# Row-wise gathers in two of four graph layers, with coalesced edge loads and half of the node features parked in DRAM

**Profile.** The page is one execution under the profiler, slowest core; times in us unless marked ns, Lnnn a source line. Parts: engine busy times, 40 slices in busy tenths (PEclk is TensorE's granted clock), DMA queues, the critical chain, the costliest instruction groups (busy, mean ns, idle before and its releaser), DMA issues. The chain is left out here.

```text
span 6580.1 us, 113728 instructions
## 1 busy us (share of the span) xinstructions
PE 4451.8 (68%) x21582; PEld 3403.9 (52%) x21583; DVE 3511.6 (53%) x11197; ACT 1918.0 (29%) x5540; POOL 3778.7 (57%) x3395
## 2 busy tenths in 40 slices
PE   1888888888345555656777777777765666666667
PEld 1666666666234444444565656565554444444445
DVE  5655555555443232332655655555565555656555
ACT  2322222222122222222322222222243333333333
POOL 2888888888356666665255555555515454555443
PEclk9555555555577777777889888888886667777667
DMA  4666665666434454444244444444412222222222
GB/s 135 101 90 93 89 93 92 90 92 90 95 112 152 155 156 152 154 154 148 97 138 139 140 136 138 136 141 134 137 55 39 37 38 37 37 38 37 37 38 44
DMA packets 822279, 660.17 MB, mean 100 GB/s; under 512 B 444329, under 2 KB 711251, under 8 KB 820826
## 3 DMA queue, kind: packets, MB, share of 16 engines
q0 software_dynamic: 214432, 287.62, 22.0%
q1 hardware_dynamic: 607674, 370.53, 20.3%
q10 hardware_dynamic: 96, 1.20, 0.1%
HBM read 464.78 MB, written 225.68 MB: 105 GB/s over the span
## 5 line engine op out<-in xcount | busy, mean ns | idle before, releaser
L670 POOL DMA_INDIRECT G<-table,src_it x2496 | 2417.5, 969 | 2121.0 <-issue 651.1
L1388 DVE TENSOR_TENSOR big<-psum,big 128x129 f32 (+2 forms) x2496 | 823.6, 330 | 1225.0 <-remote 596.0
L642 POOL DMA_INDIRECT sums<-work,idx x832 | 1284.1, 1543 | 318.4 <-issue 179.2
L800 PE MATMUL psum<-work 128*128 128x128 f32 x1664 | 631.0, 482 | 192.8 <-DVE work L1435 115.0
L887 PE MATMUL psum<-big,oh 128*128 128x256 f32 x1664 | 643.7, 554 | 8.2 <-ACT big L1091 3.5
L1037 ACT ACTIVATE work<-psum,work 128x128 f32<-128x128 f32 x832 | 305.4, 367 | 1066.4 <-PE psum L792 667.4
L800 PEld LDWEIGHTS psum<-work 128*128 128x128 f32 x1664 | 414.0, 308 | 384.0 <-DVE work L1435 243.5
L747 PE MATMUL psum<-We,work 64*128 64x256 f32 x1664 | 347.0, 552 | 375.1 <-ACT work L1016 295.0
L1375 DVE TENSOR_TENSOR oh<-iota,rel_it 128x512 f32<-128x512 f32 x625 | 438.5, 702 | 298.5 <-remote 143.5
L792 PE MATMUL psum<-big,work 128*128 x1664 | 586.1, 455 | 0.0
L887 PEld LDWEIGHTS psum<-big,oh 128*128 128x128 f32 x1664 | 444.7, 280 | 134.0 <-issue 41.8
(11 more groups left out here) (230 smaller groups left out, 7709.9 us busy)
## 6 DMA issues: line engine op xcount, KB each, us to landing
e_pre<-work SPq DMA_DIRECT2D x208, 512.0 KB
work<-e_pre SPq DMA_DIRECT2D x208, 512.0 KB
G<-e_src SPq DMA_DIRECT2D x832, 64.0 KB
G<-table,src_it POOLq DMA_INDIRECT x2496
work<-e_a SPq DMA_DIRECT2D x832, 32.0 KB
e_a<-in_edge_attr_dram SPq DMA_DIRECT2D x51, 488.0 KB
sums<-work,idx POOLq DMA_INDIRECT x832
work<-e_a SPq DMA_DIRECT2D x832, 4.0 KB
```

The source lines that it names most:

```text
L642: pool.indirect_dma_start(sums[k % COPIES], bass.IndirectOffsetOnAxis(ap=idx[:, k:k + 1], axis=0), z_out[:, k, :], None, compute_op=ALU.ad ...
L670: pool.indirect_dma_start(G[:, k, 0:wid], None, tab, bass.IndirectOffsetOnAxis(ap=src_it[:, n:n + 1], axis=0)).then_inc(quad_in[k // 4], 16)
L800: t.matmul(bank[4 + s % 2][:, 0:P], same[:, s % 4, :], scaled[:, s % 4, :], start=True, stop=True).then_inc(ph["sum_done"], 1)
L1388: v.tensor_tensor(to, ps, to, ALU.add).then_inc(EDGE[layer]["acc_done"], 1)
```

**Starting point.**

| | us |
|---|---|
| median of 3 runs (6579.94 to 6586.99) | 6580.35 |
| profiled execution | 6581.73 |
| span of the profiled execution | 6580.1 |
| PE / DVE / POOL busy | 4451.8 / 3511.6 / 3778.7 |
| ACT busy | 1918.0 |

**Task.**

```python
h = relu(layernorm(x)); x = x + L0(h)   # weighted sum of h[src] per dst, W0, batch norm, relu
h = relu(layernorm(x)); x = x + L1(h)   # below
h = relu(layernorm(x)); x = x + L2(h)   # edge MLP with gates, mean per dst
h = relu(layernorm(x)); x = x + L3(h)   # below

# L1
messages   = relu(h @ W_msg.T + b_msg)
aggregated = segment_sum(messages[src], dst)
out        = relu(aggregated @ W_upd.T + b_upd) + h

# L3: w0..w3 are four column blocks of a small MLP of edge_attr_8, es/ev are edge_attr_4
se, ve   = s[src], v[src]                       # 32 and 3 x 32 features
mid_s    = [w0 * se * es,  w3 * sum_i(ve_i * ev_i) / sqrt(3)]
mid_v    = [(w1 * se) * ev,  (w2 * es) * ve]
out      = linear(segment_sum([mid_s, mid_v], dst) / 4)
```

**Change tried.** Layers 1 and 3 gather each *row* once (782 instead of 832 gathers) and keep the rows in longer rings. One-hots, aggregation and sums still run over items and pick their row out of the ring by a register.

- Setup builds a second list of sources, `row_cols`, in row order: two more POOL loads, one more conversion, seven more transposes and copies. It rests in DRAM and is fetched into `src_row` before layers 1 and 3.
- Layer 1: the ring `G1` has 128 rows of 129 numbers in `big`. PE loads 16 row numbers every four quads and takes row number modulo 128 as the slot.
- Layer 3: loads, products, scaling and gathers go by 196 quads of rows; one DMA now loads four rows of an attribute. The messages lie in a ring of 64 rows (`RING3`) that overlays the end of `X`. So blocks 22 to 49 of `X` (`KEEP` = 22) go to DRAM (`x_keep`) before the stage and come back after it. The small tiles move from `big` to `work`, the sums from the first to the second half of `big`'s used part.
- `row_steps` is the new loop: 16 unrolled steps, a loop over whole turns, and the rest unrolled. The predicates `row` and `item` say whether a step has row work and item work; after the 196th row quad only item work is left.

```diff
+ROWS4 = (ROWS + 3) // 4
+RING1, RING3 = 128, 64
+KEEP = (NBT * (D + L3W) - RING3 * L3W) // D
...
+        msg3 = x_and_big[:, KEEP * D:NBT * (D + L3W)].rearrange("p (r f) -> p r f", f=L3W)
+        G1 = big[:, NBT * 129:NBT * 129 + RING1 * 129].rearrange("p (r f) -> p r f", f=129)
...
+        def row_steps(eng, turn, depth, top, body):
+            for q in range(16):
+                if q % 4 == 0:
+                    top(4 * q)
+                body(q, q, lambda lag: q >= lag, lambda lag: q >= lag)
+            whole = ROWS4 // turn * turn
+            with eng.Fori(16, whole, turn) as q:
+                for k in range(turn):
+                    if k % 4 == 0:
+                        top(q * 4 + 4 * k)
+                    body(q + k, k, lambda lag: True, lambda lag: True)
+            for q in range(whole, depth):
+                if q % 4 == 0:
+                    top(4 * q)
+                body(q, q % 16, lambda lag: q - lag < ROWS4, lambda lag: q - lag < QUADS)
...
             def load_small_rows():
-                def top(item):
-                    sp.load(regs, row_row[0:1, bass.ds(item + LEAD, RING)])
-                    for j in range(4):
-                        r = sp.snap(regs[k % 4 * 4 + j], min_val=0, max_val=ROWS - 1)
-                        sp.dma_start(a8q[:, k, j, :], e_a8[bass.ds(r * P, P), :]).then_inc(attr3[k], 16)
-                        sp.dma_start(a4q[:, k, j, :], e_a4[bass.ds(r * P, P), :]).then_inc(attr3[k], 16)
-                quad_steps(sp, 0, top, body, 8)
+                    for to, of in ((a8q, e_a8), (a4q, e_a4)):
+                        sp.dma_start(to[:, k % 8, 0:n, :], of[at_rows, :].rearrange("(j p) f -> p j f", p=P)).then_inc(attr3[k % 8], 16)
+                row_steps(sp, 16, ROWS4, lambda item: None, body)
...
                 if layer == 3:
                     load_fc()
+                    sp.dma_start(x_keep, X[:, KEEP:NBT, :]).then_inc(kept, 16)
+                    sp.dma_start(src_row, row_cols).then_inc(kept, 16)
+                    sp.wait_ge(kept, 64)
+                if layer == 1:
+                    sp.dma_start(src_row, row_cols).then_inc(kept, 16)
+                    sp.wait_ge(kept, 32)
...
                 if layer == 3:
+                    sp.dma_start(X[:, KEEP:NBT, :], x_keep).then_inc(kept, 16)
...
-                for n in range(ITEMS):
-                    k = n % RING
-                    if k % 4 == 0 and n >= RING:
+                for n in range(ITEMS if layer == 2 else ROWS):
+                    k = n % ring
+                    if n % 4 == 0 and n >= RING:
                         pool.wait_ge(freed, n // 4 - 3)
...
             def edges1():
-                            mm = t.matmul(bank[2 * o + j // 2][:, j % 2 * wid:(j % 2 + 1) * wid], oh[:, n, :], G[:, n, 0:wid], start=True, stop=True)
+                            slot = pe.snap(regs[k % 4 * 4 + j], min_val=0, max_val=ROWS - 1) % RING1
+                            mm = t.matmul(bank[2 * o + j // 2][:, j % 2 * wid:(j % 2 + 1) * wid], oh[:, (k - 1) % 4 * 4 + j, :],
+                                          at(G1, slot), start=True, stop=True)
...
             def edges3():
-                                          msg3[:, k % 4, j, :], start=True, stop=True)
+                                          at(msg3, slot), start=True, stop=True)
```

More of the change, by code:

```diff
@@ L203, in gnn_layers @@
         attr_in = [sem(f"attr_in{k}") for k in range(RING)]
-        quad_in, QUAD_BEFORE = [sem(f"quad_in{k}") for k in range(4)], [None] + [64 * (QUADS // 4) * q for q in range(3)]
+        quad_in, QUAD_BEFORE = [sem(f"quad_in{k}") for k in range(4)], [None, 4 * [0]] + [
+            [64 * (QUADS // 4) * q + 16 * sum(min(4, ROWS - 4 * g) for g in range(k, ROWS4, 4)) for k in range(4)] for q in range(2)]
         e_out, e_back = [sem(f"e_out{k}") for k in range(2)], [sem(f"e_back{k}") for k in range(2)]
@@ L660, in _ @@
                 if layer == 3:
-                    g.memset(spare3[:, 0:512], 0.0).then_inc(fc_zero, 1)
-                g.memset(big[:, 0:NBT * wid], 0.0)
+                    g.memset(fc_both, 0.0).then_inc(fc_zero, 1)
+                g.memset(flat3(acc[layer]), 0.0)
+                if layer == 1:
+                    g.memset(G1[:, :, 128:129], 1.0)
                 barrier(pool)
@@ L665, in _ @@
                 freed = EDGE[layer][(None, "agg_done", "eg_done", "prod_done")[layer]]
-                for n in range(ITEMS):
-                    k = n % RING
-                    if k % 4 == 0 and n >= RING:
+                ring = RING1 if layer == 1 else RING
+                for n in range(ITEMS if layer == 2 else ROWS):
+                    k = n % ring
+                    if n % 4 == 0 and n >= RING:
                         pool.wait_ge(freed, n // 4 - 3)
-                    pool.indirect_dma_start(G[:, k, 0:wid], None, tab,
-                                            bass.IndirectOffsetOnAxis(ap=src_it[:, n:n + 1], axis=0)).then_inc(quad_in[k // 4], 16)
+                    to, of = (G1[:, k, 0:D] if layer == 1 else G[:, k, 0:wid]), (src_it if layer == 2 else src_row)
+                    pool.indirect_dma_start(to, None, tab,
+                                            bass.IndirectOffsetOnAxis(ap=of[:, n:n + 1], axis=0)).then_inc(quad_in[n // 4 % 4], 16)
                 barrier(pool)
@@ L687, in _ @@
             mm.then_inc(meta_T, 1)
-            m_f = big[:, 3 * META:6 * META]
+            m_f = big[:, 3 * META:7 * META]
             pe.wait_ge(meta_rel, 1)
-            for q in range(3 * CHUNKS):
+            for q in range(4 * CHUNKS):
                 b = q % 6
@@ L737, in edges1, with top, body @@
                 ph, wid = EDGE[1], acc[1].shape[2]
-                def body(q, k, live):
+                regs = [pe.alloc_register(f"grow_{k}") for k in range(RING)]
+                def top(item):
+                    pe.load(regs, row_row[0:1, bass.ds(item + (LEAD - 4), RING)])
+                def body(q, k, row, live):
                     if live(1):
@@ L759, in body @@
                         o = (k - 1) % 2
-                        pe.wait_ge(quad_in[(k - 1) % 4], QUAD_BEFORE[1] + landed(64, 4, q, k, 1))
+                        if row(1):
+                            short = 16 * (4 - LAST4) if isinstance(q, int) and q == ROWS4 else 0
+                            pe.wait_ge(quad_in[(k - 1) % 4], landed(64, 4, q, k % 4, 1) - short)
                         if live(1 + 2):
@@ L862, in edges3, with top, body @@
                 pe.wait_ge(fc_ready, 1)
-                def body(q, k, live):
-                    if live(1):
-                        if live(2):
+                regs = [pe.alloc_register(f"mrow_{k}") for k in range(RING)]
+                def top(item):
+                    pe.load(regs, row_row[0:1, bass.ds(item + (LEAD - 16), RING)])
+                def body(q, k, row, item):
+                    if row(1):
+                        if row(2):
                             pe.wait_ge(ph["hid_done"], q - 1)
@@ L899, in body @@
                         mm.then_inc(ph["w_done"], 1)
-                quad_steps(pe, 4, lambda item: None, body, 8)
+                row_steps(pe, 16, QUADS + 4, top, body)
                 barrier(pe)
@@ L1090, in body @@
                         for j in range(4):
-                            last = a.activation(msg3[:, o % 4, j, 0:P], pr3[:, o % 2, j, 0, :, :].rearrange("p t f -> p (t f)"),
+                            last = a.activation(msg3[:, o % 16 * 4 + j, 0:P], pr3[:, o % 2, j, 0, :, :].rearrange("p t f -> p (t f)"),
                                                 ACT.Copy, scale=a4q[:, o % 8, j, 0:1])
                         last.then_inc(ph["es_done"], 1)
-                quad_steps(act, 3, lambda item: None, body, 8)
+                row_steps(act, 16, ROWS4 + 3, lambda item: None, body)
                 barrier(act)
@@ L1524, in top, with body @@
                     dve.load(regs, blk_row[0:1, bass.ds(item + (LEAD - 20), RING)])
-                def body(q, k, live):
+                def body(q, k, row, item):
                     def add(j):
                         add_item(3, regs[k % 4 * 4 + j], bank[4 + (k - 1) % 2 * 2 + j // 2][:, j % 2 * 256:j % 2 * 256 + 256],
-                                 4 * q - 20 + j if live(6) or j else None)
+                                 4 * q - 20 + j if item(6) or j else None)
                     o = k - 3
```

143 lines of the change are left out of this document (81 added, 62 removed).

**Outcome.** The edit saved 3.2% of the run time.

| | us |
|---|---|
| before, median of 4 runs (6579.94 to 6586.99) | 6583.02 |
| after, median of 4 runs (6362.82 to 6379.55) | 6369.64 |
| after, span of the profiled execution | 6370.4 |
| forecast (range) | 6024.0 (5962 to 6225) |

The ratio is 0.9678, 95% interval 0.9664 to 0.9693. The change is faster, by 213 us instead of 557, and the time lies above the range.

The account below looks back on a forecast made before the run. SP's small edge loads, slowed by POOL's gathers, were taken to bound layers 1 and 3. From 6581.7 us: -543 (layer 3) - 21 (layer 1) + 4 (setup) + 2 (parking X, row numbers) = 6024 us, range 5962 to 6225.

Parts of the forecast that it names:

- The price of the loads: Layer 3: SP pays by the DMA, so two coalesced loads cost 2 x 1.69 = 3.4 us a quad beside gathers.
- By the piece, in full: Rival, layer 3: coalescing brings nothing, a row quad stays at 7.67 us, kernel 6506 us; chance 0.11.
- by the piece, half: Rival, layer 3: SP pays by the piece beside gathers, less in POOL's pauses; 5.7 us a quad, 6122 us; chance 0.19.
- What is late next: Layer 3 after the loads: POOL 4.99, DVE 4.90 us a quad, buffered by four ring slots; 5.2 us taken.
- The other terms of layer 3: Layer 3 besides row quads: 9 us pipeline filling, 37 us for twelve item quads, 9 us before the node update.
- signs of being wrong that were named: SP's lines staying in the chain, DVE or PE without pauses over 5.7 us a quad, layer 1 over 1255 us.
- PE slow: Rival, layer 3: clock stays at 0.50, PE needs 6.9 us a quad, kernel 6356 us; chance 0.05.
- Over 0.8 in layer 3: Sign of being right: PE's granted clock in layer 3 rises over 0.8, from 0.72 before.
- Layer 1: 196 quads stay at 5.96 us, twelve without gathers take 4.24 us each; 21 us gained.
- SP's five transfers: Layer 1: four loads and one store a quad on SP set its pace of 5.96 us.
- the prediction's circle: Layers 1 and 3: POOL waits for DVE, DVE for PE, PE for SP, whose issue pace depends on POOL.
- Around the layers: Setup adds about 4 us; saving and restoring X and fetching row numbers are mostly hidden, 2 us showing.

Follow-up runs that it names:

- e4: Changed kernel, layer 3's loop issuing no attribute loads and products reading a constant tile instead of gathered rows; 6373.29 us, 6.83 us per quad.
- e16: Changed kernel with layer 3's two attribute loads per quad cut into eight again; 6367.40 us, ratio 0.9877 to the kernel before, 7.39 us per quad.
- e14: Changed kernel gathering only two of each four rows in layer 1, layer 3 as changed; 5900.31 us, layer 3 at 6.74 us per quad.
- e3: Changed kernel with layer 3's aggregation matmuls 32 columns wide instead of 256; 6388.17 us, 6.88 us per quad.
- e5: Changed kernel gathering only two of each four rows in layer 3; 5929.06 us, 5.11 us per quad.
- e6: Changed kernel gathering three of each four rows in layer 3; 5939.99 us, 5.17 us per quad.
- e8: Changed kernel gathering two of each four rows in layer 3, POOL filling unused SBUF in place of each other gather; 5940.27 us, 5.13 us per quad.
- e18: Changed kernel with a 310-column fill on POOL behind every gather of layers 2 and 3; 5994.98 us, ratio 0.9294 to the kernel before.
- e2: Changed kernel plus four unused matmuls on PE in every row step of layer 3; 6424.05 us beside 6594.53 of before, 7.06 us per quad.
- e9: The changed kernel itself run once more, unmodified, beside the kernel before; ratio 0.9683.
- e11: Changed kernel with a 400-column fill on POOL behind every gather of layer 3, gathers 1.56 us apart; 92 us faster than e9.
- e1: Changed kernel with layer 3's aggregation, sums and one-hots one loop step later; 6397.17 us, ratio 0.9696 to the kernel before.
- e12: Changed kernel with a 640-column fill on POOL behind every second gather of layer 3; 6242.8 us, 127 us faster than e9.

**Why the prediction was wrong.**

*The price of the loads: right.* Two DMAs a quad cost nothing at the pace that the kernel now has (e4). SP takes 3.6 us for them beside gathers, where 2 x 1.69 = 3.4 was put. Eight cost 0.65 us per quad more (e16 against e14), with the same pieces. "By the piece, in full" (6506 us) and "by the piece, half" (6122 us) fall: SP's lines are gone from the chain, and PE does not wait for loads. The Trainium skill, page "DMA: Bandwidth & Descriptors", section "Why small descriptors are slow", was brought up for the former. It charges the descriptors of a transfer. Here the packets hardly fell, from 8 x 144 to 2 x 528 a quad by the traces of before and of e3, and joining DMAs still saved time; so the saving is not what that section charges.

*What is late next: the step that failed.* "I take 5.2 us" named POOL, DVE and PE by their busy time and let ring slots buffer them. What it left out is that the engines are not independent: POOL's gathers, 1.25 us apart, hold back PE's updates. Two quads cost 8 x 1.25 us of gathers, 1.8 us until the updates are let through and 1.8 us of products before POOL is released: 13.6, measured 13.7. The difference, 196 x (6.85 - 5.2) = 323 us, is nearly the whole miss of 346. The other terms of layer 3 hold: 10.7 us to the first product (9 forecast) and 43 us from the last product to the last sums (46).

As a pace of DVE and PE alone 5.2 us was good: e5, e6 and e8, in which POOL gathers less, run at 5.11 to 5.17. That e6's layer 3 lasts 1108 us, just the forecast's 1069 and 39 us of node update, is partly luck, since it has three gathers of four and ran in a faster group. No run that gathers all rows reaches that pace; the best, spaced, is 6.05 (e18). Of the signs of being wrong that were named none came: neither SP's lines in the chain, nor DVE or PE without pauses, nor a longer layer 1.

*The hint was there.* SP's step of 1.69 us beside gathers and 0.54 us in their pause was seen to hang on POOL, but read as a price of SP's loads alone. The gathers slow PE's updates too, and both effects go when the gathers are spaced. That the two have one cause is likely, but not shown. And the trace before has "remote" waits in the same layer (here from 4880 us to the end), which I passed over (104 of 250 PE updates in 600 us of it are late):

```profile
DVE big L1388 <- remote: 171.0, 45, 5.1
```

*PE slow (6356 us)* is nearest to the time and still wrong: with the clock at 0.84 (e2) or at 0.50 throughout (e3) the pace is 7.06 and 6.88 us, hardly another. That its 6.9 us a quad meets the measured 6.85 is luck. "Over 0.8 in layer 3" was wrong for the forecast, but the clock was 0.84 to 0.86 there in e5, e6 and e8, which run at its pace.

*Layer 1: the size right* (-23.5 us against -21), by the twelve quads without gathers: the time from layer 1's last gather to layer 2's first grew by 46.8 us, 3.9 us for each of them, where 4.24 was put. That SP's five transfers set the rest whatever POOL does is refuted (e14); whether the gathers act through SP, as in the prediction's circle, or through PE's updates is open. Its 516-byte slots cost nothing that shows: 5.97 us per quad against 5.96. *Around the layers:* 14 us passed more until layer 1's first gather, where setup was put at 4; by layer 0's first scatter setup has 10.8 us of them, but only 5.2 in e9, the same kernel, so how far it was mis-sized is not clear. Parking X stayed hidden: from layer 2's last gather to layer 3's first 130.8 us, before 134.5.

**What to carry to other kernels.**

Next to an engine that issues indirect DMAs back to back, don't take the sum of busy times as the next bound: look at how long after a producer's record its waiters start, and whether that time ends where the gathers pause. If it does, try spacing the gathers; 310 columns of idle work behind each, which moved them 0.23 us further apart, were worth 2% here, in two layers 4%. When a wait's releaser is unknown, remove the candidates one at a time; here three plausible ones fell before the right one was formed.

**What the runs showed of the hardware.**

Where nothing holds them, PE's semaphore updates come about 0.01 us after the record's end (a median of 0.014 in e11 and e8), also while POOL fills SBUF. Within a row of gathers 1.25 us apart they come up to 8 us later (8.2 in e1, 6.6 in the change). Rows of two with a pause behind them hold next to nothing (6 of 408 late in e5); pairs that follow each other closely still hold a fifth (61 of 278 in e12). At 1.43 us from gather to gather most updates are late, at 1.56 none, and SP's steps show the same edge, while DVE's and ACT's updates show nothing of it. What is shared, and whether PE's update, the PSUM write that it reports or PE's work behind its record is held, no run shows.

The Trainium skill, page "Perfetto Trace Analysis", sections "Tensor Engine Instruction (MATMUL, LD_WEIGHTS)" and "DMA Instruction — SWDGE (GPSIMD)", says that PE's recorded end is an estimate and the update follows PSUM's acknowledgement, and that POOL's record of such a DMA ends with the making of its descriptors. The traces fit both: updates can come long after the record's end, and the 0.94 us of a gather's record are not all that a gather costs others. The acknowledgement itself no trace shows.
